# Rows of minus the maximum: turned by TensorE in the score ring and placed by two DMAs a group

### What does this kernel compute?

```python
scores = jnp.einsum('bhqd,bhkd->bhqk', q, k) / np.sqrt(HEAD_DIM)   # HEAD_DIM = 8, 16 heads
attn = jax.nn.softmax(scores, axis=-1)                              # exp(s - max) / sum
out = jnp.einsum('bhqk,bhkd->bhqd', attn, v)
```

### What does the change do?

The three parts of minus the maximum lie side by side, 12 columns for a group. TensorE transposes the 128x12 bf16 block into a bank of the ring (a new fill, "rows0" to "rows3", one for each group, due at step 2 of the group ahead of it, and one group earlier in the causal loop), ScalarE copies the 12x128 result to SBUF, and two DMAs place it. VectorE's transpose, its place in VectorE's order and six of eight DMAs go. In the last step of a tile the fill now comes ahead of the next tile's first scores. The rows for the first groups are turned and copied ahead of the loop.

```diff
-        self.mparts = sb(ctx, "minus_max_parts", [P, 4, 32], BF16)
-        self.mrow = sb(ctx, "minus_max_rows", [P, 4, 32], BF16)
+        self.mparts = sb(ctx, "minus_max_parts", [P, 4, 2, 3, 2], BF16)
+        self.mrow = sb(ctx, "minus_max_rows", [12, 4, P], BF16)
...
+    def rows_in(self, g):
+        ahead, group = divmod(g + self.lead - self.late, 4)      # late: 2 if causal else 1
+        return group, ahead
     def due(self, i, s):
+        steps = self.span.steps(i)
+        g, u = s // steps, s % steps
+        names = []
+        if u == min(2, steps - 1):
+            group, ahead = self.rows_in(g)
+            if not self.span.causal or i + ahead < NT:
+                names.append(f"rows{group}")
         if not self.span.causal:
-            return self.extras.get(s)
-        return "out" if i > 0 and s == min(4, 4 * self.span.steps(i) - 2) else None
+            return names + ([self.extras[s]] if s in self.extras else [])
+        return names + (["out"] if i > 0 and s == min(4, 4 * steps - 2) else [])
...
-    ML = 16 * 8
+    ML = 16 * 2
...
-            def load_max(g, tile, k):
-                slot = slot_of(tile, k)
-                sp.wait_ge(mrow_ready, tile * G + (g + 1))
+            def load_max(g, slot):
                 for j in range(2):
-                    for b in range(4):
-                        sp.dma_start(at.q[64 * j + ROWS:64 * j + ROWS + 3, slot, 2 * g:2 * g + 2, 32 * b:32 * b + 32],
-                                     at.mrow[32 * b + 6 * j:32 * b + 6 * j + 6, g, :]).then_inc(max_loaded[g], 16)
+                    sp.dma_start(at.q[64 * j + ROWS:64 * j + ROWS + 3, slot, 2 * g:2 * g + 2, :],
+                                 at.mrow[6 * j:6 * j + 6, g, :]).then_inc(max_loaded[g], 16)
+            def load_later_max(i, g, k):
+                group, tile, parity = rows_of(i, g, k)
+                if exists(tile):
+                    sp.wait_ge(s2_read, ring.read_when(i, ring.place(i, f"rows{group}")))
+                    load_max(group, slot_of(tile, parity))
...
+            def turn_rows(g, bank):
+                return nc.tensor.transpose(c.ps[:, bank, :].bitcast(BF16)[0:12, 0:P],
+                                           at.mparts[:, g, :, :, :].rearrange("p j n a -> p (j n a)"), c.identb[:, :])
...
+                elif name[:4] == "rows":                         # in TensorE's fill()
+                    pe.wait_ge(mparts_ready, count)
+                    turn_rows(int(name[4]), bank).then_inc(s2_ready, 1)
...
+                elif name[:4] == "rows":                         # in ScalarE's empty()
+                    nc.scalar.activation(at.mrow[:, int(name[4]), :], bank.bitcast(BF16)[0:12, 0:P], ACT.Copy).then_inc(s2_read, 1)
...
-            def turn_max(g, tile):                               # VectorE
-                dve.wait_ge(mparts_ready, tile * G + (g + 1))
-                v.transpose(at.mrow[:, g, :], at.mparts[:, g, :]).then_inc(mrow_ready, 1)
...
-                    for unit in units[:2]:
-                        maximum(group, unit, tile)
-                    if exists(before_tile):
-                        turn_max(before, before_tile)
-                    for unit in units[2:4]:
+                    for unit in units[:4]:
                         maximum(group, unit, tile)
```

More of the change, by code:

```diff
@@ L221 @@
 class AttentionConstants:
-    FILLS = 4
+    FILLS = 3
     def __init__(self, c, at, buffers):
@@ L233, in gpsimd @@
         g.memset(at.v[:, :, :, :, :], 1.0).then_inc(self.filled, 1)
-        g.memset(at.mparts[:, :, :], 0.0).then_inc(self.filled, 1)
         g.memset(at.one[:, :], 1.0).then_inc(self.filled, 1)
@@ L323, with __init__ @@
     BANK0, BANKS = 4, 3
-    def __init__(self, span, routed):
-        self.span = span
+    def __init__(self, span, lead, routed):
+        self.span, self.lead, self.late = span, lead, 2 if span.causal else 1
         self.extras = {4: "out", 13: "outT", 17: "proj", 21: "q"} if routed else {4: "out"}
@@ L333, in __init__ @@
             self.size = len(self.fills(0))
+            assert self.size % self.BANKS == 0
+    def rows_in(self, g):
+        ahead, group = divmod(g + self.lead - self.late, 4)
+        return group, ahead
     def due(self, i, s):
+        steps = self.span.steps(i)
[5 more added lines that the diff above has]
+                names.append(f"rows{group}")
         if not self.span.causal:
-            return self.extras.get(s)
-        return "out" if i > 0 and s == min(4, 4 * self.span.steps(i) - 2) else None
+            return names + ([self.extras[s]] if s in self.extras else [])
+        return names + (["out"] if i > 0 and s == min(4, 4 * steps - 2) else [])
     def fills(self, i):
@@ L349, in fills @@
                 order += [(s + 1, 0), (s + 1, 1)]
-            if self.due(i, s):
-                order.append(self.due(i, s))
+            order += self.due(i, s)
         return order
@@ L366, in free_when @@
     def free_when(self, i, n):
[L368 to L371, removed]
+        return self.number(i, n + 1)
     def read_when(self, i, n):
@@ L398, in attention_loop @@
     span = Span(tri is not None)
-    ring = Ring(span, routed is not None)
+    ring = Ring(span, lead, routed is not None)
     SLOTS = 2 if tri is None else 3
@@ L406, in first_pass_of, with rows_of @@
         return (group, i + 1, 1 - k, r + k) if ahead else (group, i, k, r)
-    def max_before(i, g, k):
-        ahead, group = divmod(g + lead - 1, G)
+    def rows_of(i, g, k):
+        group, ahead = ring.rows_in(g)
         return (group, i + 1, 1 - k) if ahead else (group, i, k)
@@ L453, in attention_loop @@
     s2_ready, s2_read, pv_done = c.sem("attn_s2_ready"), c.sem("attn_s2_read"), c.sem("attn_pv_done")
-    negm_ready, mparts_ready, mrow_ready = c.sem("attn_negm_ready"), c.sem("attn_mparts_ready"), c.sem("attn_mrow_ready")
+    negm_ready, mparts_ready = c.sem("attn_negm_ready"), c.sem("attn_mparts_ready")
+    first_rows_turned, first_rows_copied = c.sem("attn_first_rows_turned"), c.sem("attn_first_rows_copied")
     oT_copied, oT_filled = c.sem("attn_oT_copied"), c.sem("attn_oT_filled")
@@ L504, in tile_loads @@
                 for g in range(G):
-                    group, tile, parity = max_before(i, g, k)
-                    if exists(tile):
-                        load_max(group, tile, parity)
+                    load_later_max(i, g, k)
                     if g == 0:
@@ L516, in routed_loads @@
                 for g in range(G):
-                    load_max(*max_before(i, g, k))
+                    load_later_max(i, g, k)
                     if g == 0:
@@ L544, in _ @@
                 load_q(1, 1)
-            for g in range(lead - 1):
-                load_max(g, 0, 0)
+            for g in range(lead - ring.late):
+                sp.wait_ge(first_rows_copied, g + 1)
+                load_max(g, 0)
             rounds = each_tile(sp, routed_loads if routed else tile_loads)
@@ L596, in split_max @@
                 pool.wait_ge(negm_ready, tile * G + (g + 1))
-                parts = at.mparts[:, g, 0:12].rearrange("p (j n a) -> p n j a", j=2, n=3)
-                split(at.negm[:, 4 * g:4 * g + 4].rearrange("p (a j) -> p j a", j=2), [parts[:, n] for n in range(3)],
+                split(at.negm[:, 4 * g:4 * g + 4].rearrange("p (a j) -> p j a", j=2), [at.mparts[:, g, :, n, :] for n in range(3)],
                       at.rest[:, g, :].rearrange("p (j a) -> p j a", j=2), link, mparts_ready)
@@ L744, in whole_tile @@
                         second_pass(s + 1, i, k)
-                    elif exists(i + 1):
-                        second_pass(0, i + 1, 1 - k)
[L747 to L751, removed]
+                    for name in ring.due(i, s):
+                        if name == "proj":
+                            fill(name, i, ring.place(i, name), k, ring.read_when(i, ring.place(i, "outT")))
+                        elif name[:4] == "rows":
+                            rows, tile, _ = rows_of(i, g, k)
+                            fill(name, i, ring.place(i, name), k, tile * G + (rows + 1))
+                        else:
+                            fill(name, i, ring.place(i, name), k, r * 16 + 32)
+                    if s == last_step and exists(i + 1):
+                        second_pass(0, i + 1, 1 - k)
                     group, tile, parity, load_round = first_pass_of(i, g, k, r)
@@ L775, in _ @@
                     first_pass(g, unit, 0, 0, 0)
+                if g > 0 and g - 1 < lead - ring.late:
+                    pe.wait_ge(mparts_ready, g)
+                    turn_rows(g - 1, ring.BANK0 + 3 - g).then_inc(first_rows_turned, 1)
+            pe.wait_ge(first_rows_copied, lead - ring.late)
             if routed:
@@ L838, in _ @@
                     nc.scalar.activation(routed.qT[:, :], c.ps[:, ring.BANK0 + k, 0:P], ACT.Copy).then_inc(first_q_copied, 1)
+            for g in range(lead - ring.late):
+                act.wait_ge(first_rows_turned, g + 1)
```

(10 more changed lines are left out.)

### What did one profiled run look like?

The page is one execution under the profiler, slowest core; times in us unless marked ns, Lnnn a source line. Parts: engine busy times, 40 slices in busy tenths (PEclk is TensorE's granted clock), DMA queues, the critical chain, the costliest instruction groups (busy, mean ns, idle before and its releaser), DMA issues. The chain is left out here.

```text
span 5378.8 us, 143641 instructions
## 1 busy us (share of the span) xinstructions
PE 3682.4 (68%) x55035; PEld 1989.6 (37%) x55035; DVE 3231.9 (60%) x3991; ACT 2557.0 (48%) x4624; POOL 698.0 (13%) x1502
## 2 busy tenths in 40 slices
PE   1688888417997965558441677777777777777747
PEld 0344444203455732224331333333333334333314
DVE  2677777516892149974321666666666666666644
ACT  1567776304774432112110455656565656566532
POOL 0000000001100007740200010111111111111120
PEclk6788888757998977778675787878888888788767
DMA  3000000110000012200333433333433343433320
GB/s 54 12 8 6 7 8 6 23 35 10 11 6 13 20 53 107 94 4 4 61 105 108 87 82 80 81 79 82 86 79 80 82 86 75 84 82 80 79 53 20
DMA packets 188780, 286.62 MB, mean 53 GB/s; under 512 B 109592, under 2 KB 154334, under 8 KB 163930
## 3 DMA queue, kind: packets, MB, share of 16 engines
q1 hardware_dynamic: 183466, 272.07, 22.2%
q0 software_dynamic: 4656, 5.18, 0.4%
HBM read 220.57 MB, written 41.52 MB: 49 GB/s over the span
## 5 line engine op out<-in xcount | busy, mean ns | idle before, releaser
L801 ACT ACTIVATE channels_qk<-psum 128x512 f32<-128x512 f32 (+1 forms) x3908 | 2107.7, 591 | 1304.7 <-PE psum L683 1158.1
L858 DVE TENSOR_REDUCE l2f_chunk_max<-psum 128x2 f32<-128x1024 f32 x1168 | 1387.5, 1220 | 765.8 <-PE psum L656 762.1
L858 DVE TENSOR_REDUCE chunk_max<-psum 128x2 f32<-128x1024 f32 (+2 forms) x848 | 951.4, 1159 | 306.5 <-PE psum L656 236.8
L683 PE MATMUL psum<-l2f_q_parts,l2f_k_parts 51*128 51x128 bf16 x9224 | 530.9, 242 | 484.5 <-DMA l2f_q_parts<-l2f_minus_max_rows 343.0
L704 PE MATMUL psum<-channels_qk,l2f_v_and_ones 128*9 128x128 f32 x18448 | 839.4, 309 | 30.8 <-issue 30.8
L683 PEld LDWEIGHTS psum<-l2f_q_parts,l2f_k_parts 51*128 51x128 bf16 x9224 | 298.2, 103 | 873.8 <-issue 536.7
L704 PEld LDWEIGHTS psum<-channels_qk,l2f_v_and_ones 128*9 128x9 f32 x18448 | 425.9, 97 | 402.9 <-issue 209.6
L656 PE MATMUL psum<-l2f_k_parts,l2f_q_parts 48*128 48x512 bf16 x2336 | 527.3, 447 | 20.1 <-DMA l2f_q_parts<-l2f_gathered_q_parts 12.1
L704 PE MATMUL psum<-channels_qk,v_and_ones 128*9 128x128 f32 x12560 | 533.5, 293 | 0.1
L656 PE MATMUL psum<-k_parts,q_parts 48*128 48x512 bf16 (+3 forms) x1696 | 345.2, 406 | 241.8 <-DMA q_parts<-q_parts_dram 225.9
L683 PE MATMUL psum<-q_parts,k_parts 51*128 51x128 bf16 x6280 | 339.7, 231 | 221.1 <-DMA q_parts<-minus_max_rows 166.4
(11 more groups left out here) (474 smaller groups left out, 3466.5 us busy)
## 6 DMA issues: line engine op xcount, KB each, us to landing
l2f_k_parts<-l2f_k_parts_dram SPq DMA_DIRECT2D x298, 192.0 KB
l2f_v_and_ones<-expert_v_dram SPq DMA_DIRECT2D x37, 1152.0 KB, 5.2
l2f_k_parts<-l2f_k_parts_dram SPq DMA_DIRECT2D x298, 128.0 KB
l2f_k_parts<-l2f_k_parts_dram SPq DMA_DIRECT2D x298, 64.0 KB
l2f_q_parts<-l2f_minus_max_rows SPq DMA_DIRECT2D x1160, 0.4 KB
q_parts<-minus_max_rows SPq DMA_DIRECT2D x1032, 0.4 KB
l1a_bc_rows<-ssm_rows_dram SPq DMA_DIRECT2D x16, 1024.0 KB, 5.6
expert_v_dram<-l2f_v_and_ones SPq DMA_DIRECT2D x8, 1152.0 KB, 6.9
```

The source lines that it names most:

```text
L683: last = nc.tensor.matmul(c.ps[:, bank[j], (2 * kk + pp) * P:(2 * kk + pp + 1) * P], kx(k)[64 * j:64 * j + ROWS + 3, pair, kt * P:(kt + 1) ...
L801: nc.scalar.activation(at.prob[:, s % 4, j, 0:kts, :].rearrange("p k q -> p (k q)"), c.ps[:, ring.bank(i, n), 0:kts * 2 * P], ACT.Exp, sca ...
L858: v.tensor_reduce(at.mx[:, 4 * g + 2 * pp:4 * g + 2 * pp + 2, chunk], c.ps[:, 2 * (n % 2):2 * (n % 2) + 2, 0:span.width(tile, chunk)], X, ...
```

### How long did it take before?

| what | value |
|---|---|
| time, median of 3 (lowest, highest) | 5381.61 us (5370.77, 5388.61) |
| the profiled execution: its time, its span | 5380.44 us, 5378.8 us |
| granted TensorE clock, mean | 0.795 of full speed |
| busy: PE, DVE, ACT, POOL | 68%, 60%, 48%, 13% |
| VectorE, one maximum of 128x1024 scores (routed loop) | x1168, 1220 ns |
| ScalarE, one exponential of 128x512 | x3908, 591 ns |
| DMA issues of rows: routed loop, the two of layer 0 | x1160, x1032, 0.4 KB each |

### What was expected?

With the row waits gone, VectorE was to bound each group. Gains of 400 us (routed), 125 (first) and about 30 (causal), some 550 together, less 10 for TensorE waiting on GpSimd's split, gave 4840 us, between 4680 and 5090.

### What happened to the run time?

New time over old: 0.9339, so faster.

| what | before | after |
|---|---|---|
| time, median (lowest, highest) | 5382.99 us (5370.77, 5388.61) | 5026.57 us (4997.24, 5052.95) |
| ratio, 95% interval | | 0.9339, 0.9285 to 0.9394 |
| first loop, us per tile | 51.2 | 43.5 |
| both loops of layer 0, first to last maximum | 1459.5 us | 1298.2 us |
| routed loop, the same | 2191.3 us (60.9 a tile) | 2003.8 us (55.7 a tile) |

A forecast was written before the change was run, and what follows sets the result against it.

The forecast's parts named there:

- its largest term: Routed loop: 60.8 us a tile falls to 49.5 over 36 tiles, a gain of 400 us in all.
- The main cause: All attention loops: eight DMA issues of 0.74 us delay each group's rows; two instead take 4.4 us off the path.
- The added work: Each group's path: TensorE's turn and ScalarE's copy add about 1 us, plus about 0.5 us of ring time.
- the case in which the prediction saw the kernel end slower: All 272 groups: ring held up about 0.6 us each while rows still land late, 5545 us; chance of slower 0.04.
- First and causal loop: Layer 0: first loop from 52 to 44 us a tile over 16 tiles, 125 us; causal loop about 30 us net.
- the slow clock: After waits the clock is granted 0.50; most slow stretches should vanish, 4 us a tile staying in the routed loop.
- 42.5 us a tile for VectorE: VectorE's bound once waits vanish: 10.6 us a group, from eight reductions of 1.22 us, a short one and added work.
- 0.7 us of added work a group: VectorE's group time: raised from 9.9 to 10.6 us for added work in the 42.5 us a tile.
- The wait of 2.3 us should nearly vanish: Start of each group: TensorE's 2.32 us wait for its rows nearly goes, and most slow stretches with it.
- About 3 us for stalls at the loop's edges, which stay: Routed loop: about 3 us a tile of edge stalls, unchanged, added to VectorE's 42.5 on the way to 49.5.

### Why was the prediction right, and where its largest term missed?

**The main cause was named rightly.** The kernel gained 356 us because two DMAs instead of eight place the rows of minus the maximum of each group of heads. The prediction said that each group waited for its rows because eight DMA issues of 0.74 us stood on the path, and that two instead of eight would take 4.4 us off it. With all else as in the changed kernel and only the number of DMAs for the rows put back to eight, the kernel took 5595.4 us against 5026.6, and the rows were used 1.2 us after the last issue, as before the change; with four it took 5091.6. The waits for the DMAs of the rows, 578 us over the three loops before (TensorE's matmuls and weight loads), were 143 after: 436 us less, for 356 us of time.

**The added work was sized about right.** The prediction put the turn by TensorE and the copy by ScalarE at about 1 us more on the path. From the end of GpSimd's split of minus the maximum into bf16 parts to the first issue the traces of the first loop show 1.3 us before and 2.0 after (medians). Where the rows then land before the next group's scores it costs no wait (1.7 to 3.1 us to spare in the first loop, where four DMAs, 1.5 us more, left the time at 716.9 against 715.7 us), and otherwise a lot: with eight DMAs behind the turn, which then start 3.3 us after the split, the kernel is 205 us slower than before. So the case in which the prediction saw the kernel end slower, at 5545 us, rows that land late while the ring also turns them, is real, but only with the eight DMAs.

**First and causal loop: right.** Forecast 52 to 44 us a tile and 125 us gained; measured 51.2 to 43.5, 123 us. With the waits the slow clock went (granted 0.88 to 0.94), as forecast, and VectorE, busy for 610 of 695 us, is the limit between the edges of a round of two tiles. Some luck is in the fit: the forecast's 42.5 us a tile for VectorE counts 0.7 us of added work a group for which it gives no reason, and measured is 40.6 us for a tile without an edge (279.5 to 320.1 us, from one group's split to that of the same group a tile on) and 5.5 more for the edge of each round. The causal loop was to give 30 us and gave 38.

**Routed loop: this term failed.** Forecast 60.8 to 49.5 us a tile, 400 us; measured 60.9 to 55.7, 187.5 us. That the whole still ended inside the range is owed to the range's width. Two steps of this term were off.

- "The wait of 2.3 us should nearly vanish" held for the issue, not for the transfer. Once a tile the rows are issued right behind six key transfers of 768 KB and are used 5.7 us after their issue instead of 1.2; TensorE still waited 112 us for them. With those six issued behind the rows instead, these waits fell to 24 us and the loop by 52 us, or by 38 where the sixty idle instructions of the next point stood in both kernels. In the trace of before this didn't show: the last of eight issues came some 6 us behind the keys, and the rows were used 1.2 us after it. The Trainium skill, page "DMA: Bandwidth & Descriptors", section "Queues, rings and completion order", says that each DMA engine consumes the descriptors of a ring in order; the trace agrees, the small rows waited for the large keys.
- "About 3 us for stalls at the loop's edges, which stay" took over a stall of TensorE of 6.2 us a round. After the change ScalarE stalled there twice a round, 181.8 us in all or 5.05 a tile, with one exponential between the two stalls; the trace of before shows no such stall of ScalarE. Sixty idle instructions ahead of the loop, which only move its loop body to other addresses, removed the second stall and 63 us of the loop. That stall comes from where the program lies and not from the new way to place the rows.

Both edits together, the keys behind the rows and the idle instructions, brought the loop to 52.9 us a tile. The rest to 49.5 isn't settled. ScalarE's remaining stall at each round (91.5 us), TensorE's stalls without a releaser (132 us) and the slow clock behind either lie there, and no run separated them. TensorE's stall at the round's start, 6.2 us before, isn't gone but hidden behind ScalarE's first: with four DMAs for the rows, and TensorE's program as in the changed kernel, it shows in all 17 rounds, with two DMAs in two of them.

### What carries over to other kernels?

Count the issues on a queue that stand between a result and the engine that waits for it: here they cost 0.74 us each, and six more of them on each group's path, behind the turn by TensorE, made 569 us. What they cost depends on the slack, so two issues more cost 65 us and the next four 504. Before forecasting that a wait vanishes, look at what will then stand ahead on the same queue, and take stalls without a releaser at a loop's branch as a cost that any edit of the loop, or of code ahead of it, can move by tens of us, and that can hide one behind another.

### What did the runs show of the hardware that was not expected?

- Sixty instructions that only wait for what has long happened, ahead of a loop, made the kernel 50 us faster: each round's stalls on ScalarE went from two to one, 181.8 to 97.9 us in 18 rounds. An 8 KB transfer of program code lands inside each of them. A stall at the routed loop's branch, beside the key transfers, took 5.8 us on average (97.9 us in 17), one in the first loop, whose DMA share is 0.03, 1.6 to 1.9 us; that the transfers make the difference was not tried.
- The clock follows the stalls: TensorE stood 5.84 us until 3597.7 and 3.93 us until 3603.6, behind ScalarE's two stalls. In the 11 us from 3596 to 3607 the granted clock was 0.50 (1.2 GHz), and from 3608 to 3615 it was 0.98 (windows of the changed kernel).

```profile
3596.00:3607.00 11.00, 4.94 (x59) 2.32 (x63) 2.94 (x3) 4.86 (x10) 0.00 (x0) 0.50 0.25 51
3608.00:3615.00 7.00, 6.91 (x148) 3.73 (x142) 5.33 (x5) 5.35 (x11) 0.00 (x0) 0.98 0.11 22
```
